# First weights in quarters, and two output groups among the last head's tiles, in a causal transformer layer

**Profile.** One profiled execution on the slowest core, in us unless ns is written; L12 is line 12 of the kernel. 1 busy time (PEld: TensorE's weight loads), 2 busy tenths in 40 slices (PEclk: granted clock), 3 DMA queues, 4 the chain that ended last, 5 costly groups with the idle time before them and its releaser, 6 DMA issues.

```text
span 2025.1 us, 33503 instructions; the slowest of 8 cores (2021.7 to 2025.1 us)
## 1 busy us (share of the span) xinstructions
PE 1981.3 (98%) x10804; PEld 1035.9 (51%) x10804; DVE 1462.6 (72%) x2544; ACT 742.3 (37%) x915; POOL 187.2 (9%) x154
## 2 busy tenths in 40 slices
PE   5999999999999999999999999999999999999997
PEld 3566666666666554444444444444444444444443
DVE  0355555554555557999889889789789798898988
ACT  0233333333343442254153253243342441441534
POOL 2000000000000133101001001001001001001026
PEclk9999999999999999999999999999999999999999
DMA  9946466564564685221011021011110110111564
GB/s 156 133 85 112 80 107 107 87 98 83 93 111 83 100 167 200 102 84 32 32 63 38 27 63 42 23 62 42 53 53 22 53 53 22 53 53 44 114 143 169
DMA packets 172504, 164.17 MB, mean 81 GB/s; under 512 B 139696, under 2 KB 139696, under 8 KB 167216
## 3 DMA queue, kind: packets, MB, share of 16 engines
q1 hardware_dynamic: 157472, 102.25, 20.3%
q0 software_dynamic: 14864, 59.77, 16.5%
HBM read 153.48 MB, written 16.78 MB: 84 GB/s over the span
## 4 chain that ended last, share of the span: by engine, by line
PE 96%; DMA 2%; DVE 1%; issue 1%; ACT 0%; POOL 0%; POOLq 0%; DVEq 0%; ACTq 0%; SPq 0%
PE ps L1482 38%; PE ps L1583 17%; PE ps L1237 10%; PE ps L1263 10%; PE ps L1324 5%; PE ps L1251 5%; PE ps L1280 3%; PE ps L1593 2%; PE ps L1356 2%; PE ps L1393 1%; DMA wst<-wv 1%; PE ps L1370 1%; DMA AWa<-AWa 1%; PE ps L1457 0%; PE ps L1382 0%
## 5 line engine op out<-in xcount | busy, mean ns | idle before, releaser
L1482 PE MATMUL ps<-AZa,wst 128*128 128x512 bf16 x3072 | 669.1, 379 | 0.2
L1482 PEld LDWEIGHTS ps<-AZa,wst 128*128 128x128 bf16 x3072 | 300.2, 98 | 363.4 <-issue 2.3
L813 DVE TENSOR_SCALAR_CACHE_REDUCE AWa<-ps 128x512 f32<-128x512 f32 x192 | 125.0, 688 | 178.7 <-PE ps L1280 177.1
L1583 PE MATMUL ps<-AZa,AWa 128*128 128x512 bf16 x1120 | 246.3, 379 | 0.7
L1146 DVE TENSOR_TENSOR AXa<-ps,AXa 128x512 f32<-128x512 f32 x360 | 229.2, 683 | 21.6 <-DVE AXa L1146 15.1
L1263 PE MATMUL ps<-wst,AXa 128*128 128x256 bf16 x1792 | 204.8, 273 | 0.0
L717 ACT ACTIVATE AWa<-AWa,gsc_s 128x512 f32<-128x512 f32 x128 | 92.2, 721 | 292.5 <-DVE AWa L988 218.0
L1263 PEld LDWEIGHTS ps<-wst,AXa 128*128 128x128 bf16 x1792 | 175.3, 98 | 26.1
L1583 PEld LDWEIGHTS ps<-AZa,AWa 128*128 128x128 bf16 x1120 | 109.0, 98 | 134.5 <-issue 3.9
L711 ACT ACTIVATE AWa<-ps 128x512 f32<-128x512 f32 x128 | 75.2, 595 | 251.5 <-PE ps L1482 247.4
L933 DVE TENSOR_TENSOR wst<-stgu 128x1024 bf16<-128x1024 uint8 x128 | 153.3, 1219 | 12.7 <-PE ps L1482 11.5
(11 more groups left out here) (132 smaller groups left out, 2124.1 us busy)
## 6 DMA issues: line engine op xcount, KB each, us to landing
stgu<-wg SPq DMA_DIRECT2D x32, 512.0 KB, 4.5
stgu<-wu SPq DMA_DIRECT2D x32, 512.0 KB, 4.8
stgd<-wd SPq DMA_DIRECT2D x64, 256.0 KB, 5.1
wst<-wqk POOLq DMA_DIRECT2D x16, 512.0 KB, 6.4
AXa<-xkv POOLq DMA_DIRECT2D x16, 512.0 KB, 40.0
wst<-wv POOLq DMA_DIRECT2D x8, 1024.0 KB, 10.9
stgu<-wqk POOLq DMA_DIRECT2D x16, 512.0 KB, 6.0
AXa<-wout POOLq DMA_DIRECT2D x16, 512.0 KB, 9.1
```

Source lines behind the costliest of these rows:

```text
L813: e.tensor_scalar(dst, ps[(c - 1) % 4][:, 0:nn], 0.0, -3.0e38, OP.add, OP.max, accum_out=mx4[:, 4 * s + kc:4 * s + kc + 1]).then_inc(s_cp, 1)
L1482: r = e.matmul(out, slot[n % NSLOT][:, dc * 128:(dc + 1) * 128], x[:, dc * 512:(dc + 1) * 512], start=(first and dc == 0), stop=(dc == 7), ...
L1583: m = e.matmul(down_bank(s, t), hblock(ha)[:, kk, t * 128:(t + 1) * 128], wblock(j, wa)[:, kk * 512:(kk + 1) * 512], start=(kk == 0 and s ...
```

**Timings so far.**

| | before |
|---|---|
| device time, median of 3 (lowest to highest) | 2027.45 us (2027.34 to 2028.74) |
| profiled execution: device time / span of its slowest core | 2026.68 / 2025.1 us |
| busy over the span: TensorE, VectorE, ScalarE, GpSimd | 98%, 72%, 37%, 9% |
| chain that ended last | TensorE 96%, DMA 2%, VectorE 1% |
| TensorE waits: constants at the start / V weight | 18.6 / 3.0 us |
| TensorE waits: first transposed tiles (line 1356) | 1.6 us |
| TensorE waits: line 1294 for normalised tiles (line 841) | 3.6 + 2.2 us, 6 times |
| 703 to 719 us, busy: TensorE, VectorE, ScalarE | 10.73, 15.25, 15.07 us |
| 690 to 735 us (45 us): TensorE busy | 36.63 us |

**Task.**

```python
# x: (4, 2048, 2048) f32; 16 heads of 128; FFN width 8192, weights int 0..255
def _L0_attn_ref(x, w_qkv, b_qkv, w_out, b_out):
    qkv = jnp.einsum('bsd,ed->bse', x, w_qkv) + b_qkv
    ...
    scores = jnp.einsum('bhqd,bhkd->bhqk', q, k) / math.sqrt(Hd)
    causal = jnp.triu(jnp.full((S, S), -jnp.inf, dtype=scores.dtype), k=1)
    attn = jax.nn.softmax(scores + causal[None, None], axis=-1)
    out = jnp.einsum('bhqk,bhkd->bhqd', attn, v)
    ...
    return jnp.einsum('bsd,ed->bse', out, w_out) + b_out

def _L0_ffn_ref(...):            # _dequant: (wq - 128) * scale[:, None]
    g = jnp.einsum('bsh,ih->bsi', hidden_state, Wg)
    u = jnp.einsum('bsh,ih->bsi', hidden_state, Wu)
    return jnp.einsum('bsi,hi->bsh', jax.nn.silu(g) * u, Wd)

x = _layernorm(x + _L0_attn_ref(x, ...), axis=-1)
x = _layernorm(x + _L0_ffn_ref(x, ...), axis=-1)
```

**Modification.** The first head's K, Q and V weights are loaded in four quarters each, in the order K, x, Q, V for every quarter of the model dimension, with a semaphore for each quarter; before, they came whole. The second V weight is loaded without a wait for the second head's first K group. In the last head the scores use banks 2 and 3 only, so a chunk waits for the one two before it (the last one for the one before it), not four before it. Output group 0 (banks 0 and 1) and the first steps of group 1 (banks 3 and 7) stand among tiles 119 to 127, group 1's rest around and behind the last product with V.

```diff
+def score_bank(c):
+    if c <= S_PER_HEAD * (NH - 1):
+        return (c - 1) % 4
+    return 2 if c == S_PER_HEAD * NH else 2 + (c - 1) % 2
+def score_before(c):
+    if c <= S_PER_HEAD * (NH - 1):
+        return c - 4
+    return c - 1 if c == S_PER_HEAD * NH else c - 2
+def out_bank(m, b):
+    return (3, 7)[b] if m == 1 else 2 * (m % 3) + b
+EARLY = {119: ((0, 0, 3),), 120: ((0, 3, 6),), 121: ((0, 6, 8),), 122: ((0, 8, 10),), 123: ((0, 10, 12),),
+         124: ((0, 12, 14),), 125: ((0, 14, 15), (1, 0, 1)), 126: ((1, 1, 3),), 127: ((1, 3, 5),)}
...
-            load_wk(0)
-            load_x(0, (0,))
-            load_wq(0)
-            load_wv(0)
-            load_x(0, (1, 2, 3))
+            for g in range(4):
+                e.dma_start(WK[0][:, g * 512:(g + 1) * 512],
+                            wqk_d.ap()[16][:, 4 * g:4 * g + 4, :]...).then_inc(k0_dma[g], 16)
+                load_x(0, (g,))
+                e.dma_start(WQ[0][:, g * 512:(g + 1) * 512],
+                            wqk_d.ap()[0][:, 4 * g:4 * g + 4, :]...).then_inc(q0_dma[g], 16)
+                e.dma_start(WV[:, g * 1024:(g + 1) * 1024],
+                            wv_d.ap()[0][:, 4 * g:4 * g + 4, :]...).then_inc(v0_dma[g], 16)
...
             for h in range(NH - 2):
-                e.wait_ge(pj_mm, group_no(h, "k", 0) + 1)
+                if h:
+                    e.wait_ge(pj_mm, group_no(h, "k", 0) + 1)
                 if h % 2 == 0:
                     load_wv(h // 2 + 1)
...
                     if c > 4:
-                        e.wait_ge(s_cp, c - 4)
-                    e.matmul(ps[(c - 1) % 4][:, 0:nn], QT2[h % 2][:, j * 128:(j + 1) * 128],
+                        e.wait_ge(s_cp, score_before(c))
+                    e.matmul(ps[score_bank(c)][:, 0:nn], QT2[h % 2][:, j * 128:(j + 1) * 128],
...
-            def first_group(lo, n):
+            def early_products(m, lo, hi):
                 if lo == 0:
-                    e.wait_ge(s_cp, S_PER_HEAD * NH - 2)
-                    e.wait_ge(o_cp, 2 * NH - 2)
-                for ac in range(lo, lo + n):
-                    if ac % 2 == 0:
+                    e.wait_ge(o_cp, 2 * NH - 5 if m == 0 else 2 * NH - 2)
+                    e.wait_ge(s_cp, S_PER_HEAD * (NH - 1) if m == 0 else S_PER_HEAD * NH - 2)
+                    if m == 1:
+                        e.wait_ge(ptb_cp, upper_copies(NH * NQT - 1))
+                if m == 0 and lo <= 14 < hi:
+                    e.wait_ge(o_cp, 2 * NH - 2)
+                for ac in range(lo, hi):
+                    if m == 0 and ac % 2 == 0:
                         e.wait_ge(wo_dma[ac // 2 % 3], 16 * (ac // 2 // 3 + 1))
-                    out_product(0, 0, 0, ac)
+                    out_product(m, m, 0, ac)
...
-                    if n >= NH * NQT - 4:
-                        first_group(2 * (n - NH * NQT + 4), 2)
+                    for m, lo, hi in EARLY.get(n, ()):
+                        early_products(m, lo, hi)
                     if n >= LAST:
                         transpose_p(n)
...
-            first_group(8, 1)
+            early_products(1, 5, 6)
             attend(NH * NQT - 1)
-            first_group(9, 6)
+            early_products(1, 6, 11)
             e.wait_ge(o_cp, 2 * NH)
-            first_group(15, 1)
+            early_products(0, 15, 16)
+            early_products(1, 11, 16)
```

More of the change, by code:

```diff
@@ L255, in build_nc @@
         wv_dma = ent(nc.semaphore("wv_dma"))
+        k0_dma = [ent(nc.semaphore(f"k0_dma{i}")) for i in range(4)]
+        q0_dma = [ent(nc.semaphore(f"q0_dma{i}")) for i in range(4)]
+        v0_dma = [ent(nc.semaphore(f"v0_dma{i}")) for i in range(4)]
         wo_dma = [ent(nc.semaphore(f"wo_dma{i}")) for i in range(3)]
@@ L500, in load_wv @@
                 e.dma_start(WV, wv_d.ap()[g].rearrange("p c f -> p (c f)")).then_inc(wv_dma, 16)
-            load_wk(0)
-            load_x(0, (0,))
-            load_wq(0)
-            load_wv(0)
-            load_x(0, (1, 2, 3))
+            for g in range(4):
+                e.dma_start(WK[0][:, g * 512:(g + 1) * 512],
+                            wqk_d.ap()[16][:, 4 * g:4 * g + 4, :].rearrange("p c f -> p (c f)")).then_inc(k0_dma[g], 16)
+                load_x(0, (g,))
+                e.dma_start(WQ[0][:, g * 512:(g + 1) * 512],
+                            wqk_d.ap()[0][:, 4 * g:4 * g + 4, :].rearrange("p c f -> p (c f)")).then_inc(q0_dma[g], 16)
+                e.dma_start(WV[:, g * 1024:(g + 1) * 1024],
+                            wv_d.ap()[0][:, 4 * g:4 * g + 4, :].rearrange("p c f -> p (c f)")).then_inc(v0_dma[g], 16)
             for tc in range(1, 4):
@@ L812, in scores @@
                     if kc + 1 < KC_OF[j]:
-                        e.tensor_scalar(dst, ps[(c - 1) % 4][:, 0:nn], 0.0, -3.0e38, OP.add, OP.max,
+                        e.tensor_scalar(dst, ps[score_bank(c)][:, 0:nn], 0.0, -3.0e38, OP.add, OP.max,
                                         accum_out=mx4[:, 4 * s + kc:4 * s + kc + 1]).then_inc(s_cp, 1)
                     else:
-                        e.tensor_tensor_reduce(dst, ps[(c - 1) % 4][:, 0:nn], mask_s[:, 512 - nn:512],
+                        e.tensor_tensor_reduce(dst, ps[score_bank(c)][:, 0:nn], mask_s[:, 512 - nn:512],
                                                1.0, -3.0e38, OP.add, OP.max,
@@ L943, in _ @@
                     lo = half * 1024 + b * 512
-                    e.tensor_tensor(x[:, lo:lo + 512], ps[2 * (m % 3) + b][:], x[:, lo:lo + 512],
+                    e.tensor_tensor(x[:, lo:lo + 512], ps[out_bank(m, b)][:], x[:, lo:lo + 512],
                                     OP.add).then_inc(rs_ok, 1)
@@ L1234, in proj_k @@
                 if c == 0:
-                    e.wait_ge(wk_dma[h % 2], 16 * (h // 2 + 1))
+                    e.wait_ge(wk_dma[h % 2], 16 * ((h + 1) // 2))
                 for dc in range(NDC):
@@ L1246, in proj_q @@
                 if a == 0:
-                    e.wait_ge(wq_dma[h % 2], 16 * (h // 2 + 1))
+                    e.wait_ge(wq_dma[h % 2], 16 * ((h + 1) // 2))
                 for dc in range(NDC):
@@ L1259, in proj_v @@
                 if c == 0:
-                    e.wait_ge(wv_dma, 16 * (g + 1))
+                    e.wait_ge(wv_dma, 16 * g)
                 for t in range(2):
@@ L1323, in out_product @@
                 for b in range(2):
-                    r = e.matmul(ps[2 * (m % 3) + b][:],
+                    r = e.matmul(ps[out_bank(m, b)][:],
                                  Oattn[:, ac * 1024 + t * 128: ac * 1024 + t * 128 + 128],
@@ L1366, in _ @@
                     e.wait_ge(x_dma[4 * tc + g], 16)
-                    if tc == 0 and g == 0:
-                        e.wait_ge(wk_dma[0], 16)
+                    if tc == 0:
+                        e.wait_ge(k0_dma[g], 16)
                     for dc in range(4 * g, 4 * g + 4):
@@ L1374, in _ @@
                             m.then_inc(pj_mm, 1)
[L1375 to L1379, removed]
+                    if tc == 0:
+                        e.wait_ge(q0_dma[g], 16)
+                    elif g == 0:
+                        e.wait_ge(pj_ev, 2 * tc)
                     for dc in range(4 * g, 4 * g + 4):
@@ L1385, in _ @@
                             m.then_inc(pj_mm, 1)
-                    if tc == 0 and g == 0:
-                        e.wait_ge(wv_dma, 16)
+                    if tc == 0:
+                        e.wait_ge(v0_dma[g], 16)
                     for i in range(4):
@@ L1462, in _ @@
             for m, (t, half) in enumerate(OUT_ORDER):
-                if m == 0:
+                if m < 2:
                     continue
```

**Effect.** Change in run time: +0.53%.

| | before | after |
|---|---|---|
| device time, median of 4 (lowest to highest) | 2027.39 us (2026.93 to 2028.74) | 2039.86 us (2039.67 to 2040.29) |
| ratio to before, 95% interval | | 1.0053 [1.0039, 1.0068] |
| profiled execution: device time / span of its slowest core | 2026.68 / 2025.1 us | 2039.95 / 2038.3 us |

The account below looks back on a forecast made before the run. TensorE, busy 98% of the span, was taken to bound the kernel. From 2027.4 us, 4 off at the start and 2 off in the last head gave 2021.4 us, range 2018 to 2025.5.

Parts of the forecast that it names:

- TensorE is the bound, and its idle time and slow matmuls at the start are what can change.: Whole kernel: TensorE busy 98% of the span; gains must fill its idle time or shorten slow matmuls, at start and last head.
- TensorE begins at 18.61 us, unchanged.: Start of the kernel: TensorE begins after the constants, at 18.61 us, and the change was expected to leave that unchanged.
- The transfers run at some 170 GB/s throughout.: Loads at the start: at some 170 GB/s, the second head's K and Q weights land near 75.5 us.
- The strongest counter case of the prediction: Quarter transfers delay x, the start gains nothing, four big last-head tiles stretch about 1 us each: 2029 us; slower given 0.04.
- The start gains 4.5 us from the V wait and the slow matmuls.: First block: the 3.0 us V wait goes, and not entering the slow stretch twice saves about 1.5 us more.
- the slow stretch: Start, until about 31 us: TensorE's matmuls at half rate, four of 512 columns taking 1.87 us, later 1.03.
- 1 to 2 us given back at the second head's weights.: Second head's K and Q weights: landing near 75.5 us, wanted near 72, so 1 to 2 us of the gain is lost.
- The 1.6 us wait for the first transposed tiles goes.: First transposed tiles: most of the 1.6 us wait goes, because the second V weight is no longer held back.
- The last head gains 2 us.: Last head: output products stand in waits for normalised tiles summing to 5.6 us; less bank waits, net -2 us.
- The prediction's 3 us for chunks that wait in the two banks: Last head: third and fourth score chunks wait for evictions of 0.69 us, about 1 us per big tile, 3 us in all.

**Why the prediction was wrong.**

The main cause: the quarters were cut out of weights that lie in memory with all columns of a partition side by side. A quarter of K or Q is then one stretch of 2 KB out of every 8 KB, a quarter of V 4 KB out of 16 KB, and read one at a time between other transfers these make the DMA engines slow: from 20 to 30 us the slowest core's moved 104 GB/s where they had moved 172, and were just as full. The stream of first weights and x ended 12 us later, and TensorE lives on it for the first 88 us. With the loads of the change alone the kernel took 2037.4 us beside 2026.3 of the kernel before. With the same transfers in the same order, but each quarter laid out in memory without gaps, it took 2027.2 us beside 2027.1, at 172 GB/s. Neither the short rows nor the order does it alone: gapped quarters in the old order, the four of a weight in a run, took 2030.3 us beside 2026.3, at 170 GB/s (157 from 8 to 20 us, for 174 in the kernel before), and the new order with K, Q and V joined into rows of 8 KB took 2028.2 us beside 2026.3, at 175 GB/s. Nor is it the change between short and long rows: with x behind all three weights in each round (one quarter of K, Q and V and one piece of x), half as many changes, the kernel still took 2041.7 us beside 2027.1.

- **TensorE is the bound, and its idle time and slow matmuls at the start are what can change.** Right. The loss, too, is TensorE waiting: 9.2 us for x, 4.3 for V, 2.5 for Q, where it had waited 3.0 for V.
- **TensorE begins at 18.61 us, unchanged.** Missed, without harm: it began at 16.23 us in the changed kernel and at 13.85 in a profiled core of the one with quarters without gaps. What moved it was not tried.
- **"The transfers run at some 170 GB/s throughout."** This is the step that failed. It was read off whole transfers with rows of 8 KB and carried over to quarters. The strongest counter case of the prediction named a slower stream, but priced both halves of the change together at 2029 us. The start alone cost 11.1 us. The time of 2039.9 us lies 14 us above the range.
- **The start gains 4.5 us from the V wait and the slow matmuls.** Wrong also with a fast stream. The first two rounds were looked at, not the fourth: the fourth x piece landed at 33.1 us in the kernel before, which used it at 34.95, so there were 2 us to be had there, as all four rounds must be in by then in either order. With weights joined into one long row, at 175 GB/s, TensorE ran through the first three rounds, waited 2.90 us for that piece, fell to half rate (sixteen V matmuls in 3.25 us for 1.91) and began the second block at 38.37 us, before at 38.30. The wait for V was moved, and the slow stretch entered twice.
- **1 to 2 us given back at the second head's weights.** It did not come up: in the changed kernel TensorE reached them at 89.8 us, in the kernel with quarters without gaps at 77.0, and did not wait for them.
- **The 1.6 us wait for the first transposed tiles goes.** Right: with TensorE 13.4 us late at the end of the projections, the first products with V stood 11.6 us late. With quarters without gaps, and TensorE not late, the wait was gone too: on core 0 the products stood at 92.5 us, before at 93.7. That the second V weight, no longer held back, did it was not tried by itself. These 1.2 us are all that core 0 gained from the start (span 2023.9 us for 2025.1), where 4 were forecast.
- **The last head gains 2 us.** It gained nothing: alone it gave a ratio of 1.0004 [0.9994, 1.0015]. The prediction's 3 us for chunks that wait in the two banks were 5.3 us (4.1 to 5.6 on the other cores), nearly the 5.8 us that the output products were meant to fill. With two banks TensorE stands at the third chunk until VectorE has normalised the tile and evicted a chunk, and the products stand behind that chunk in its program. The products did not fill that wait; they came after it, and six of them ran at half rate (2.72 us for 1.46).

The Trainium skill, "DMA: Bandwidth & Descriptors", section "Latency and other measured facts", reports full rate lost in copies whose rows lie a large power of two apart and restored by a padding of 4 KiB, advises that or contiguous tiles, and calls the aliasing of memory channels an inference. The contiguous layout agrees with the runs here (172 GB/s without gaps). The distances do not match: it measured them from 512 KiB up, while here 8 and 16 KB sufficed for 104 GB/s; for quarters taken one by one, the measurement decides. The same page of the Trainium skill gives 512 B under "Specifications" as the size from which transfers reach line rate; the rows here, of 1 KB and more as written, agree with that once the gaps are gone.

What stays open: the mechanism in the memory itself. That a quarter reads only some of the memory's channels would fit the seven kernels compared here, but no run shows channels. Nor was another distance between the rows tried than 8 and 16 KB. Also not told apart: how the 3 to 4 us of the quarters in the old order divide between the nine more transfers, the short rows and what gaps remain, and, in the last head, the two banks and the early products.

**What to carry to other kernels.**

Before a load is cut into pieces that arrive just in time, look at where each piece lies in memory: cut it so that a piece is one contiguous block, laid out for it ahead of time, and not a column strip such as 2 KB out of every 8. Then ask when the last piece can land at the stream's measured rate; if the engine already used it within 2 us of that, reordering the first ones only moves the wait. Work meant to fill a wait must stand ahead of the instruction that waits (here it stood behind, and filled nothing; the other place was not tried), and freeing PSUM banks for it can turn another instruction into the one that waits.

**What the runs showed of the hardware that was not expected.**

- The DMA engines' busy share does not tell a slow stream from a fast one: 100.5% at 104 GB/s, 101.3% at 172. Many small packets are not the sign either: 897 packets moved 172 GB/s, 582 moved 104. The GB/s column has to be read.
- With the four gapped quarters of a weight in a run the DMA engines moved 157 GB/s from 8 to 20 us and 170 from 20 to 30; with the same ones apart from each other 104 to 129 from 20 to 30 us in the slowest cores, up to 142 in others.
- TensorE fell to half rate (512 columns in 0.43 to 0.47 us) after a wait of 2.90 us for x (and four more matmuls at full rate) in one run, and after two waits of 1.56 and 1.88 us within 5 us in the last head. In the kernel before, waits of 1.29 and 1.53 us at the same place left it at full rate. The granted clock of the changed kernel was 0.79 from 24.4 to 38.3 us and 0.89 from 719 to 735 us, and 1.00 in both stretches before. The granted clock does not show every slow stretch, though: in the kernel before it was 1.00 also from 18.0 to 28.0 us, where four matmuls of 512 columns took 1.87 us and sixteen of V 3.57.
